# A shorter Householder step, and routing by groups of four tiles, in a two-layer graph network with experts

**Profiler page.** How to read it: one execution, slowest core, us unless ns; L and a number is a source line. 1 busy time by engine, 2 the same in 40 slices (tenths; PEclk the granted TensorE clock), 3 DMA queues, 4 the chain that set the end, 5 groups by cost and what they waited for, 6 DMA issues and landing times.

```text
span 1584.1 us, 23752 instructions
## 1 busy us (share of the span) xinstructions
PE 1119.9 (71%) x6492; PEld 930.0 (59%) x6492; DVE 931.1 (59%) x3417; ACT 630.8 (40%) x1771; POOL 605.0 (38%) x593
## 2 busy tenths in 40 slices
PE   3445578038773446999999588787786448999991
PEld 3444466025552334888888443565565337999990
DVE  5555588757885212666667686877642114555673
ACT  3777758003440001222222298466542113444440
POOL 2000000001446755545544610033354665666664
PEclk9999999999975757999999799899998658999995
DMA  9990000000111111222234420000011112222446
GB/s 245 429 426 40 1 1 1 0 0 6 36 33 59 59 48 53 66 63 64 61 95 126 142 102 1 14 26 30 28 46 42 50 56 61 71 74 69 115 119 212
DMA packets 59268, 125.57 MB, mean 79 GB/s; under 512 B 13132, under 2 KB 39636, under 8 KB 57600
## 3 DMA queue, kind: packets, MB, share of 16 engines
q0 software_dynamic: 20000, 73.21, 12.3%
q1 hardware_dynamic: 39136, 50.84, 11.7%
HBM read 50.83 MB, written 74.99 MB: 79 GB/s over the span
## 4 chain that ended last, share of the span: by engine, by line
PE 45%; issue 36%; another core or an unknown queue 7%; ACT 6%; DVE 2%; DMA 2%; SPq 2%; POOL 0%; DVEq 0%; POOLq 0%; ACTq 0%
PE bank L1384 14%; PE bank L1375 7%; PE bank L1372 6%; PE bank L1373 6%; PE bank L1589 3%; PE bank L1597 3%; PE bank L1360 2%; PE bank L1544 2%; ACT work L1478 2%; DMA u<-planes 1%; ACT work L1655 1%; SPq L1885 1%; ACT pay L1485 1%; ACT L841 1%
## 5 line engine op out<-in xcount | busy, mean ns | idle before, releaser
L898 POOL DMA_INDIRECT rows<-pay,slot x256 | 252.4, 986 | 466.7 <-issue 429.1
L1237 POOL DMA_INDIRECT planes<-work,goal x284 | 308.1, 1085 | 284.0 <-DVE work L1296 228.0
L1384 PE MATMUL bank<-pay 128*128 128x128 f32 (+1 forms) x1988 | 290.5, 287 | 92.2 <-issue 39.8
L1384 PEld LDWEIGHTS bank<-pay 128*128 128x128 f32 (+1 forms) x1988 | 271.1, 199 | 111.9 <-issue 45.3
L1344 ACT ACTIVATE pay<-bank,pay 128x256 f32<-128x256 f32 x284 | 124.4, 475 | 222.5 <-PE bank L1375 102.3
L1340 ACT ACTIVATE pay<-bank 128x256 f32<-128x256 f32 (+1 forms) x213 | 81.3, 383 | 319.5 <-PE bank L1373 207.0
L1375 PE MATMUL bank<-pay 128*128 128x256 f32 x568 | 139.8, 391 | 13.2 <-issue 11.9
L1317 DVE TENSOR_TENSOR pay<-pay,bank 128x256 f32<-128x256 f32 (+1 forms) x213 | 88.7, 417 | 100.0 <-issue 62.5
L1372 PE MATMUL bank<-pay 128*128 128x256 f32 (+1 forms) x426 | 133.4, 396 | 19.0 <-issue 19.0
L1373 PE MATMUL bank<-pay 128*128 128x256 f32 (+1 forms) x426 | 131.6, 391 | 0.0
L181 PE MATMUL bank<-consts,u 63*64 63x1 f32 (+61 forms) x372 | 60.4, 274 | 89.7 <-DVE u L167 88.9
(11 more groups left out here) (394 smaller groups left out, 2053.3 us busy)
## 6 DMA issues: line engine op xcount, KB each, us to landing
rows<-pay POOLq DMA_DIRECT2D x10, 3432.0 KB, 55.5
pay<-rows SPq DMA_DIRECT2D x142, 130.0 KB
u<-planes SPq DMA_DIRECT2D x64, 256.0 KB, 5.6
planes<-work,goal POOLq DMA_INDIRECT x284
wreg<-in_w SPq DMA_DIRECT2D x1, 4264.0 KB, 24.6
wreg<-in_w SPq DMA_DIRECT2D x1, 4112.0 KB, 13.4
X<-in_x SPq DMA_DIRECT2D x2, 2048.0 KB, 19.9
rows<-pay,slot POOLq DMA_INDIRECT x256
```

Of the source, the lines that this page charges most:

```text
L898: return self.nc.gpsimd.indirect_dma_start(out=xs, out_offset=bass.IndirectOffsetOnAxis(ap=self.t["slot"][:, k, q:q + 1], axis=0), in_=sel ...
L1237: nc.gpsimd.indirect_dma_start(out=planes, out_offset=bass.IndirectOffsetOnAxis(ap=t["goal"][:, j * 2 + h:j * 2 + h + 1], axis=0), in_=t[" ...
L1384: ins = T.matmul(ps[4 + j % 2][:, h * P:(h + 1) * P], t["hh"][c][0:n, h * P:(h + 1) * P], t["wst"][j % 2][0:n, at + c * P:at + (c + 1) * P ...
```

**Starting point.**

| What | Value |
|---|---|
| time, median of 3 | 1581.83 us |
| the profiled execution's own time | 1585.9 us |
| span of its profile | 1584.1 us |
| VectorE busy, 400 to 440 us and 440 to 480 us (first graph stage) | 34.23 and 34.28 of 40 us |
| TensorE busy in the same stretches | 30.78 and 28.20 of 40 us |
| the same at 1040 to 1080 us (layer 1's stage) | VectorE 29.83, TensorE 32.77, ScalarE 24.50 of 40 us |
| VectorE's wait for the gates' exponential (L874 for L841), 1040 to 1350 us | 18.7 us in 7 waits |
| activation table loads at the shared expert's Gelu (L1655) | 16 of 1283 ns |

**Task.**

```python
def _L0_gnn_ref(features, A, W1, b1, W2, b2):
    deg = jnp.sum(A, axis=0) + jnp.sum(A, axis=1) - jnp.diagonal(A)
    d_inv_sqrt = jnp.where(deg > 0, jax.lax.rsqrt(deg), 0.0)
    L_norm = d_inv_sqrt[:, None] * (jnp.diag(deg) - A) * d_inv_sqrt[None, :]
    _, U = jnp.linalg.eigh(L_norm)
    agg = jnp.einsum('mn,bnd->bmd', U.T, features)
    out = jax.nn.relu(agg @ W1 + b1) @ W2 + b2
    return jnp.einsum('nm,bmd->bnd', U, out)

def _L0_ffn_ref(x, router_w, w1, w2, w3):       # 8 experts, top 2
    probs = softmax(flat @ router_w.T)
    topk_probs, topk_idx = jax.lax.top_k(probs, 2)
    topk_probs = topk_probs / (sum(topk_probs) + 1e-09)
    ...                                          # silu(x w1) * (x w3), then w2, weighted by the gates

def _L1_gnn_ref(...): ...                        # A_hat x, two linear maps with batch norms

def _L1_ffn_ref(x, Wr, W1s, b1s, W2s, b2s, W1p, b1p, W2p, b2p):
    shared = gelu(x @ W1s + b1s) @ W2s + b2s
    topw, topi = jax.lax.top_k(softmax(x @ Wr), 2)
    ...                                          # 8 private experts with gelu, weighted by topw / sum(topw)
    return shared + routed

x = x + _L0_gnn_ref(_layernorm(x), adj, ...)
x = x + _L0_ffn_ref(_layernorm(x), ...)
x = x + _L1_gnn_ref(_layernorm(x), adj, ...)
x = x + _L1_ffn_ref(_layernorm(x), ...)
```

**Modification.** Three things. In a Householder step the matmul that brings the pivot brings the squared norm as well (two columns of the right side in place of one), so that VectorE can prepare the guarded square and the size before ScalarE's root is there; the reflector `v` and its scaled copy `y` are made on VectorE and no longer on ScalarE; one of the two sums of the first norm moves to between the root and the copy of `QA`. Routing goes by groups of four tiles in both layers (`GQ` 8 to 16), so that `choose`, `count`, `place` and `scatter` run 4 times in a layer and not 8, on twice the width. The gates leave `place` for a function of their own, which layer 1 calls one pipeline step later. The routing scratch lies in `work` behind the first six tiles.

```diff
-ND, NP, NA = 9, 6, 7
+ND, NP, NA = 12, 6, 5
...
+    unit = C[0:N, C_ID:C_ID + N]
+    alpha, square, row = ps[0][0:N, 0:1], ps[0][0:N, 1:2], ps[5]
+    sign, size, guarded, beta, inverse, root = (c[:, i:i + 1] for i in (0, 1, 2, 3, 6, 7))
     for k in range(STEPS):
         t, j = at_step(k)
-        b = k * ND
-        G = SS[:, k:k + 1]
+        G, v, y = SS[:, k:k + 1], m["VV"][0:t, k:k + 1], m["YY"][0:t, k:k + 1]
+
+        def done(n):
+            dve.wait_ge(hd, k * ND + n)
         dve.wait_ge(hp, k * NP + 1)
-        step(1, V.tensor_scalar(c[:, 0:1], alpha, 0.0, 2.0, ALU.is_ge, ALU.mult))
+        V.tensor_scalar(sign, alpha, 0.0, 2.0, ALU.is_ge, ALU.mult).then_inc(hd, 1)
+        V.tensor_scalar(guarded, square, 1e-36, None, ALU.max).then_inc(hd, 1)
+        done(1)
+        V.scalar_tensor_tensor(out=size, in0=sign, scalar=-1.0, in1=alpha, op0=ALU.add, op1=ALU.mult).then_inc(hd, 1)
+        done(3)
         dve.wait_ge(ha, k * NA + 1)
-        step(2, V.scalar_tensor_tensor(out=G, in0=c[:, 0:1], scalar=-1.0, in1=c[:, 7:8], op0=ALU.add, op1=ALU.mult))
-        step(3, V.scalar_tensor_tensor(out=c[:, 1:2], in0=alpha, scalar=G, in1=G, op0=ALU.add, op1=ALU.mult))
-        step(4, V.tensor_scalar(c[:, 2:3], c[:, 1:2], 1e-36, None, ALU.max))
-        step(5, V.reciprocal(c[:, 6:7], c[:, 2:3]), False)
+        V.scalar_tensor_tensor(out=beta, in0=root, scalar=size, in1=guarded, op0=ALU.mult, op1=ALU.add).then_inc(hd, 1)
+        V.scalar_tensor_tensor(out=G, in0=sign, scalar=-1.0, in1=root, op0=ALU.add, op1=ALU.mult).then_inc(hd, 1)
+        done(4)
+        V.reciprocal(inverse, beta).then_inc(hd, 1)
+        done(5)
+        V.scalar_tensor_tensor(out=v, in0=unit[0:t, j:j + 1], scalar=SS[0:t, k:k + 1], in1=A[0:t, t:t + 1], op0=ALU.mult,
+                               op1=ALU.add).then_inc(hd, 1)
         dve.wait_ge(hp, k * NP + 4)
         dve.wait_ge(ha, k * NA + 2)
-        step(6, V.scalar_tensor_tensor(out=m["T"][0:t, 0:t], in0=row[0:t, 0:t], scalar=SS[0:t, k:k + 1],
-                                       in1=m["QA"][0:t, 0:t], op0=ALU.mult, op1=ALU.add))
+        V.scalar_tensor_tensor(out=m["T"][0:t, 0:t], in0=row[0:t, 0:t], scalar=SS[0:t, k:k + 1],
+                               in1=m["QA"][0:t, 0:t], op0=ALU.mult, op1=ALU.add).then_inc(hd, 1)
+        done(7)
+        V.tensor_tensor(y, v, inverse[0:t, :], ALU.mult).then_inc(hd, 1)
+        done(9)
+        V.scalar_tensor_tensor(out=m["B"][0:t, 0:t], in0=m["T"][0:t, 0:t], scalar=y,
+                               in1=A[0:t, 0:t], op0=ALU.mult, op1=ALU.subtract).then_inc(hd, 1)
+        done(10)
+        dve.wait_ge(ha, k * NA + 4)
+        V.scalar_tensor_tensor(out=m["hjunk"][0:t, 0:t], in0=m["B"][0:t, 0:t], scalar=1.0, in1=m["VR"][0:t, 0:t],
+                               op0=ALU.mult, op1=ALU.mult, accum_out=c[0:t, 5:6]).then_inc(hd, 1)
+        done(11)
         dve.wait_ge(ha, k * NA + 5)
-        step(7, V.scalar_tensor_tensor(out=m["B"][0:t, 0:t], in0=m["T"][0:t, 0:t], scalar=m["YY"][0:t, k:k + 1],
-                                       in1=A[0:t, 0:t], op0=ALU.mult, op1=ALU.subtract))
-        dve.wait_ge(ha, k * NA + 6)
-        step(8, V.scalar_tensor_tensor(out=m["hjunk"][0:t, 0:t], in0=m["B"][0:t, 0:t], scalar=1.0, in1=m["VR"][0:t, 0:t],
-                                       op0=ALU.mult, op1=ALU.mult, accum_out=c[0:t, 5:6]))
-        dve.wait_ge(ha, k * NA + 7)
         dve.wait_ge(hp, k * NP + 6)
-        step(9, V.scalar_tensor_tensor(out=A[0:t, 0:t], in0=m["VRT"][0:t, 0:t], scalar=c[0:t, 5:6], in1=m["B"][0:t, 0:t],
-                                       op0=ALU.mult, op1=ALU.subtract))
+        V.scalar_tensor_tensor(out=A[0:t, 0:t], in0=m["VRT"][0:t, 0:t], scalar=c[0:t, 5:6], in1=m["B"][0:t, 0:t],
+                               op0=ALU.mult, op1=ALU.subtract).then_inc(hd, 1)
+        done(12)
...
-        from_column(ps[0][0:N, 0:1], t, t, unit[0:t, j:j + 1])
+        from_column(ps[0][0:N, 0:2], t, t, m["AI"][0:t, j:j + N + 2:N + 1])
...
         F.activation(c[:, 7:8], ps[1][0:N, 0:1], ACT.Sqrt).then_inc(ha, 1)
+        if k >= STEPS - EARLY_SUMS // 2:
+            first_norm_sum(nc, act, S, E, t, sums)
+            sums += 1
         act.wait_ge(hp, k * NP + 3)
         F.copy(m["QA"][0:n, 0:n], ps[2][0:n, 0:n]).then_inc(ha, 1)
-        act.wait_ge(hd, b + 2)
-        F.activation(m["VV"][0:n, k:k + 1], unit[0:n, j:j + 1], ACT.Identity, scale=SS[0:n, k:k + 1],
-                     bias=A[0:n, n:n + 1]).then_inc(ha, 1)
         act.wait_ge(hp, k * NP + 5)
         F.copy(VR[0:n, 0:j], ps[3][0:n, 0:j]).then_inc(ha, 1)
         act.wait_ge(hd, b + 5)
-        act.wait_ge(ha, k * NA + 3)
-        F.activation(m["YY"][0:n, k:k + 1], m["VV"][0:n, k:k + 1], ACT.Copy, scale=c[0:n, 6:7]).then_inc(ha, 1)
         F.activation(VR[0:n, j:n], ps[3][0:n, j:n], ACT.Identity, bias=SS[0:n, k:k + 1]).then_inc(ha, 1)
-        act.wait_ge(ha, k * NA + 6)
+        act.wait_ge(hd, b + 6)
+        act.wait_ge(ha, k * NA + 4)
         F.activation(m["VRT"][0:n, 0:n], VR[0:n, 0:n], ACT.Copy, scale=c[0:n, 6:7]).then_inc(ha, 1)
         if k >= STEPS - EARLY_SUMS // 2:
             first_norm_sum(nc, act, S, E, t, sums)
-            first_norm_sum(nc, act, S, E, t, sums + 1)
-            sums += 2
+            sums += 1
...
+    ch(V.tensor_copy(m["AI"][:, 0:N], ident))
...
-GQ = 8
+GQ = 16
 GROUPS = N // GQ
+GT = GQ // PAIRS
...
+def due(s, lag):
+
+    g, rest = divmod(s - lag, GT)
+    return [g] if rest == 0 and 0 <= g < GROUPS else []
...
+    def gates(self, dve, own, g):
...
+        for g in due(s, GT + 4):
+            route.count(pe, g)
...
+        for g in due(s, GT + 3):
+            route.choose(dve, own, g)
+        for g in due(s, GT + 4):
+            route.place(dve, own, g)
+            route.gates(dve, own, g)
         if 1 <= s <= TILES:
...
-PLACED = 2 * GROUPS + 3
+PLACED = TILES + 3
...
+        for g in due(s, GT + 4):
+            route.gates(dve, own, g)
+        for g in due(s, GT + 2):
+            route.choose(dve, own, g)
+        for g in due(s, GT + 3):
+            route.place(dve, own, g)
...
-        pool.wait_ge(S("a1_xh"), 2 * g + 2)
+        pool.wait_ge(S("a1_xh"), GT * (g + 1))
...
-        r = sb("rt", [P, 11 * E8 * GQ])
+        r = work[:, 6 * TOK:6 * TOK + 11 * E8 * GQ]
```

More of the change, by code:

```diff
@@ L130, in at_step, with tridiagonal_vector @@
     return trailing, trailing - 1
-def tridiagonal_vector(nc, dve, S, E, m, ps):
+def tridiagonal_vector(nc, dve, S, E, C, m, ps):
     V, c, SS = nc.vector, m["c"], m["SS"]
@@ L137, in tridiagonal_vector @@
     A = m["AI"][:, N:2 * N]
-    alpha, row = ps[0][0:N, 0:1], ps[5]
+    unit = C[0:N, C_ID:C_ID + N]
+    alpha, square, row = ps[0][0:N, 0:1], ps[0][0:N, 1:2], ps[5]
+    sign, size, guarded, beta, inverse, root = (c[:, i:i + 1] for i in (0, 1, 2, 3, 6, 7))
     for k in range(STEPS):
         t, j = at_step(k)
-        b = k * ND
[L143 to L146, removed]
-        G = SS[:, k:k + 1]
-        dve.wait_ge(hp, k * NP + 1)
-        step(1, V.tensor_scalar(c[:, 0:1], alpha, 0.0, 2.0, ALU.is_ge, ALU.mult))
-        dve.wait_ge(ha, k * NA + 1)
-        step(2, V.scalar_tensor_tensor(out=G, in0=c[:, 0:1], scalar=-1.0, in1=c[:, 7:8], op0=ALU.add, op1=ALU.mult))
-        step(3, V.scalar_tensor_tensor(out=c[:, 1:2], in0=alpha, scalar=G, in1=G, op0=ALU.add, op1=ALU.mult))
-        step(4, V.tensor_scalar(c[:, 2:3], c[:, 1:2], 1e-36, None, ALU.max))
-        step(5, V.reciprocal(c[:, 6:7], c[:, 2:3]), False)
+        G, v, y = SS[:, k:k + 1], m["VV"][0:t, k:k + 1], m["YY"][0:t, k:k + 1]
+        def done(n):
+            dve.wait_ge(hd, k * ND + n)
+        dve.wait_ge(hp, k * NP + 1)
+        V.tensor_scalar(sign, alpha, 0.0, 2.0, ALU.is_ge, ALU.mult).then_inc(hd, 1)
[3 more added lines that the diff above has]
+        done(3)
+        dve.wait_ge(ha, k * NA + 1)
+        V.scalar_tensor_tensor(out=beta, in0=root, scalar=size, in1=guarded, op0=ALU.mult, op1=ALU.add).then_inc(hd, 1)
[5 more added lines that the diff above has]
+                               op1=ALU.add).then_inc(hd, 1)
@@ L197, in tridiagonal_scalar @@
     hd, hp, ha = S("hh_dve"), S("hh_pe"), S("hh_act")
-    A, VR, SS, c = m["AI"][:, N:2 * N], m["VR"], m["SS"], m["c"]
-    unit = C[0:N, C_ID:C_ID + N]
+    VR, SS, c = m["VR"], m["SS"], m["c"]
     sums = 0
@@ L229, in basis_tensor @@
     ident, flip = C[0:N, C_ID:C_ID + N], C[0:N, C_FLIP:C_FLIP + N]
-    pe.wait_ge(S("hh_act"), STEPS * NA)
+    pe.wait_ge(S("hh_dve"), STEPS * ND)
     T.matmul(ps[7][0:N, 0:N], m["VV"], m["YY"], start=True, stop=True).then_inc(*E.on("qb_gram"))
@@ L433, in eig_vector @@
     dve.wait_ge(*E.at("lap_flipped"))
-    tridiagonal_vector(nc, dve, S, E, m, ps)
+    tridiagonal_vector(nc, dve, S, E, C, m, ps)
     SS, AI, F = m["SS"], m["AI"], m["F"]
@@ L756, in per_q @@
     return ap.unsqueeze(2).to_broadcast([P, GQ, E8])
```

(31 more changed lines are left out.)

**After the run.** Slower: a run takes 3.2% more time than it did.

The kernel after the change took 1632.27 us (median, 1627.12 to 1641.65) and the kernel before, on the same chips, 1582.94 us (1580.7 to 1584.53). The ratio of the means is 1.0321, with a 95% interval of 1.0298 to 1.0345: slower by some 50 us, where 35 us less were forecast. The profiled execution after took 1631.67 us, with a span of 1629.8 us.

A forecast was written before the change was run, and what follows sets the result against it. The Householder chain was taken as serial, its savings coming off the end; in layer 0's routing stage TensorE would soon replace VectorE as limit. Gains of 26 + 3 + 6 = 35 us gave 1547 us, between 1532 and 1563.

The forecast's parts named there:

- three gains: Whole kernel: 26 us from the Householder steps, 3 us from layer 0, 6 us from layer 1, together 35 us.
- The Householder chain: Householder steps, short instructions with nothing beside them: B starts near 135.2 instead of 135.65, 0.42 us a step, 62 steps, 26 us.
- a sum on ScalarE would hold the step back: Householder step: the sum moved ahead of QA may hold T back by some 0.1 us; if each step, chain gains only 10 us.
- The price of a group at double width: Routing on VectorE: choose estimated at 6.4 us (4.95 at 64 columns) and place at 2.1 us.
- The stage's routing ends some 12 us earlier: Layer 0's stage: four groups spare VectorE about 20 us, TensorE soon becomes the limit, so routing ends some 12 us earlier.
- The tail of 16 sends: Layer 0's last group: 16 sends of 1.28 us end 20.5 us behind its gates, before 11.6; layer 0 keeps about 3 us.
- Layer 1 "6 us earlier": Layer 1's stage: fewer waits and exponential table changes and less VectorE work end it some 6 us earlier.
- 17.1 us of GpSimd's idle: Layer 1: the longer tail of sends fits into the 17.1 us for which GpSimd idles.
- The adverse case: Whole kernel: chain gains only 10 us, both layers' last groups cost 9 us each, no shorter stage: about 1590 us; slower 0.03.

**Why the prediction was wrong.**

The prediction had 1547 us (1532 to 1563), 35 us less than before, as the sum of three gains; measured were 1632.27 us against 1582.94, ratio 1.0321. The main cause: 16 sends in one run on GpSimd hold back the semaphore signals of TensorE, the engines that wait for matmuls stop for about half of the run, and the graph stages, which were to end earlier, lost 19.0 us in layer 0 and 27.8 us in layer 1. Shown by one edit: the kernel before with nothing changed but its sends bunched to 16 took 1654.02 us against 1578.41, ratio 1.0466 (1.0432 to 1.05).

- **The Householder chain, 26 us at 0.42 us for each of 62 steps: right, a little high.** Late steps gained 0.42 us (from the root's use to the first large update, 1.19 to 0.77 us), and this part alone, in the kernel before, took 1561.24 us against 1584.39: 23.2 us, or 0.37 us a step over all 62. From the start of one step to the next, most gained 0.35 to 0.51 us, less in the early ones, and eight of 61 only 0.01 to 0.28. The fear that a sum on ScalarE would hold the step back did not come true.
- **The price of a group at double width, 6.4 us for the choice and 2.1 for the placing: right.** 6.60 and 2.30 us were measured.
- **"The stage's routing ends some 12 us earlier": the step that failed.** It spared VectorE's time and then let TensorE be the limit, and counted GpSimd's sends only as a tail behind the last group. Beside the stage they were taken as free. They are not. Measured from its own start, layer 0's stage ended its last routing 19.0 us later than before and not 12 earlier. In one run of 16 from 380.4 to 400.8 us, matmuls that end at 387.9 and 388.3 by their rows raised their semaphores at 399.70 and 403.24, 11.8 and 14.9 us late. With the second eight sends held until a later tile, in an otherwise equal kernel, the same matmuls in the same place of a run were 4.1 and 3.7 us late. The kernel before shows this as well, in a run of eight: a matmul there ended at 397.53 and raised its semaphore at 402.56. A sign of it was in the trace before the change, a small one: waits put down to "remote" although only one core runs, 1.8 us in all in layer 0's stage and one of 7.0 us at the Gelu in layer 1's.
- **The tail of 16 sends, 9 us in layer 0: right in kind, a little short.** From the end of the last routing to the last first choice sent, it cost 11.4 us more than before: the third group's sends were still under way when the fourth group's gates were made, so the last send ended 23.1 us behind them (487.22 to 510.33) and not 20.5.
- **Layer 1 "6 us earlier", its tail hidden in 17.1 us of GpSimd's idle: wrong, for the same reason.** The stage lost 27.8 us and the tail another 10.2. GpSimd's idle ahead of the first return was still 16.55 us long behind that tail: that idle waits for the expert tiles, which start behind the sends, and moves with them. Free time of an engine takes up a longer tail only if what ends that time does not hang on the tail.
- **The adverse case named was the wrong one.** It gave 1590 us from a shorter chain gain and two tails of 9 us; both tails came, near 11 and 10 us, but the chain gained 23.2 of its 26 us, and the stages, more than the tails, made the result.

By parts, as ratios: the Householder part 0.9856; with groups of two and layer 1's gates in place 0.9841, no different; with the gates one step later 0.996; with groups of four 1.0321. So later gates cost 1.2% (with groups of two) and groups of four 3.6%, some 19 and 57 us at 1583. Splitting the runs again, groups of four kept, gave 0.9986: most of the loss goes with the runs, but even then grouping bought nothing over the Householder part alone. There the first choices of layer 0 were still sent 13.3 us later than with that part alone (shifts of -11.3 and -24.6).

What stays open: which part of a send holds the signal (GpSimd's work of issuing, or the traffic of the rows) was not tried. Nor was it tried whether the matmul is late or only its signal, and whether gates in place would help with groups of four. Why later gates cost with groups of two is only read from the trace: ScalarE's wait at the Gelu for signals with no visible source is 29.0 us with them and 2.9 without. The length of a run is not all that counts: layer 1's stage, with sends in runs of eight, lost 17.7 us with the later gates and none without them, and with groups of four and split runs it lost 1.3 us in one kernel and 11.2 in another, with the same split in that layer. Where in a step a run falls seems to matter; no run varied that alone.

TensorE's granted clock fell as well, to 0.50 at 440 to 450 us, which is the lower of its two levels (1.2 GHz, against 2.4). That followed the idle: at 380 to 390 it was 1.00, and TensorE had started two matmuls at 390 to 400, where it was 0.60.

**What to carry to other kernels.**

Merging groups saves fixed instruction cost on one engine, but it also merges what each group issues: ask what the longer run does to the engines beside it, and price a run by its length and by what waits beside it, not by the issuing engine's own idle time. Where waits are put down to no visible instruction and bunch behind the end of another engine's run, test that run by itself first: here an edit of three lines, without the optimisation, gave an effect as large. Keep runs of indirect sends short while TensorE works, or place them where nobody waits for a matmul.

**What the runs showed of the hardware that was not expected.**

- Indirect sends back to back, each 0.98 us long with 0.30 us between, hold TensorE's signals from the third to fifth send of a run until 1.5 to 2.6 us behind its end, while the two signals between VectorE and ScalarE that were read came 0.03 us behind the ends of their instructions. Matmuls ending at the sixth and seventh send were 3.7 to 4.1 us late with a run of eight, 11.8 to 14.9 us with one of 16. In the second run after the change a reader's matmul ended at 432.50 and its signal came at 447.12, 14.6 us late, 2.6 us behind the run.
- The DMA engines were at 0.15 to 0.17 on average in these stretches, so the hold is not one of all DMA engines being full. The Trainium skill (SBUF — State Buffer, Who interferes with whom) says that TensorE and ScalarE never wait on anyone for a port of that memory. No run here shows a port at work; what the runs show is that matmuls' signals, and so their readers, do wait beside GpSimd's sends.
